# Second attention and gate stage: heads regrouped between engines, and other orders within a tile

## What was changed

Heads are grouped 6, 5, 5 instead of 5, 5, 6, and TensorE scores the groups in the order 1, 2, 0, so the group done head by head is scored last and has six heads. ScalarE makes the large exponentials of group 1 before and of group 2 between the casts `high(0)` and `high(1)`, and the head-by-head ones after both. VectorE's pieces of a step are put in a new order, GpSimd's `low(0)` moves behind the normalisation's small operations, and the halves of the scaling are 11 and 5 heads instead of 10 and 6. In the gate stage GpSimd makes the products of chunks 1, 2, 4, 5 and VectorE those of 0 and 3; the SiLU results have six buffers instead of three, and the order of ScalarE's and VectorE's pieces follows.

```diff
-    HG = [(0, 5), (5, 5), (10, 6)]
+    HG = [(0, 6), (6, 5), (11, 5)]
+    TURN = [2, 0, 1]
...
+    BY_POOL, BY_VECTOR = (1, 2, 4, 5), (0, 3)
... GpSimd, step3
                     scale_probs(0)
                     scale_probs(1)
-                    low(0)
...
                 if is_tile(i):
+                    low(0)
                     low(1)
... ScalarE, step3
+                if is_tile(s):
+                    exps(1)
                 if is_tile(i):
                     high(0)
                 if is_tile(s):
-                    exps_by_head()
+                    exps(2)
                 if is_tile(i):
                     high(1)
                 if is_tile(s):
-                    exps(1)
-                    exps(2)
+                    exps_by_head()
... ScalarE, gate stage
             def silus(g):
-                for m in range(3):
+                for m in range(NI):
                     silu(g, m)
-                copy_up(g, 1)
-                silu(g, 3)
-                silu(g, 4)
-                copy_up(g, 3)
-                silu(g, 5)
-                copy_up(g, 5)
+                    if m in BY_POOL:
+                        copy_up(g, m)
... VectorE, step3
-                if is_tile(s + 2):
-                    stats(n, "ln3", s + 2, st3)
-                if is_tile(s + 1):
-                    dve.wait_ge(n["x16_high"], s + 2)
-                    v.tensor_tensor(x16[:, 1, :], xn3, x16[:, 0, :], ALU.subtract).then_inc(n["x16_ready"], 1)
+                if is_tile(s):
+                    largest(1)
+                    shift(1)
                 if is_tile(j):
                     dve.wait_ge(n["attn3_out"], j + 1)
                     v.scalar_tensor_tensor(tile(j), banks[6 + j % 2][:, 0:D], unscale[:, 1:2], tile(j), ALU.mult, ALU.add)\
                         .then_inc(n["x_after_attn3"], 1)
                 if is_tile(s + 2):
+                    stats(n, "ln3", s + 2, st3)
+                if is_tile(j):
+                    dve.wait_ge(n["x_after_attn3"], j + 1)
+                    apart(dve)
+                    stats(n, "ln4", j, st4)
... the moments of ln3 and ln4 and the two additions of epsilon follow, then
                 if is_tile(s):
                     largest(2)
                     shift(2)
+                if is_tile(s + 1):
+                    dve.wait_ge(n["x16_high"], s + 2)
+                    v.tensor_tensor(x16[:, 1, :], xn3, x16[:, 0, :], ALU.subtract).then_inc(n["x16_ready"], 1)
+                if is_tile(s):
+                    largest(0)
+                    scale_largest()
                     sums(1)
                 if is_tile(s - 4):
                     (absolute maximum of xn4)
                 if is_tile(s):
                     sums(2)
                     reciprocals()
... VectorE, gate stage
             def hidden(g, more):
-                even_chunk(g, 0)
+                vector_chunk(g, 0)
                 if more:
                     quantise(g + 2)
-                if not isinstance(g, int) or g:
+                if g:
+                    largest_h(g - 1, NI - 2)
                     largest_h(g - 1, NI - 1)
-                even_chunk(g, 2)
-                for m in range(3):
-                    largest_h(g, m)
-                even_chunk(g, 4)
-                for m in range(3, NI - 1):
-                    largest_h(g, m)
+                largest_h(g, 0)
+                largest_h(g, 1)
+                vector_chunk(g, 3)
+                largest_h(g, 2)
+                largest_h(g, 3)
... TensorE, step3
                     pe.wait_ge(*landed("xT3_ready", s))
-                    scores(0)
                     scores(1)
                     scores(2)
+                    scores(0)
```

More of the change, by code:

```diff
@@ L60, in two_block_kernel @@
     GATE, UP = (1, 2, 6), (3, 4, 5)
+    SIL = 6
+    BY_POOL, BY_VECTOR = (1, 2, 4, 5), (0, 3)
     def chunk_pairs(j):
@@ L169, in two_block_kernel @@
         rec3s = col("rec3s", H)
-        nmx = col("nmx", 5)
-        nmu = col("nmu", 5)
+        nmx = col("nmx", 6)
+        nmu = col("nmu", 6)
         ve34, rs34 = col("ve34", 2), col("rs34", 2)
@@ L289, in two_block_kernel @@
         xqT = wk(NC * NT * P // 2).bitcast(BF16).rearrange("p (g t c n) -> p g t c n", g=NG, t=GT, c=NC)
-        sil = wk(3 * GW).rearrange("p (u t) -> p u t", u=3)
+        freed = xn4[:, :, :].rearrange("p t c -> p (t c)")
+        sil = [wk(GW) for _ in range(3)] + [freed[:, u * GW:(u + 1) * GW] for u in range(SIL - 3)]
         up_copy = wk(3 * GW).rearrange("p (u t) -> p u t", u=3)
@@ L327, in two_block_kernel @@
                   "xqT_ready_0", "xqT_ready_1", "gate_done", "up_done", "silu_ready", "up_copied",
-                  "h_even_ready", "h_odd_ready", "hmax_ready", "hmax_steps", "hmax_spread", "h_scale_steps",
+                  "h_pool_ready", "h_vector_ready", "hmax_ready", "hmax_steps", "hmax_spread", "h_scale_steps",
                   "h_integers", "h_widened_00", "h_widened_01", "h_widened_10", "h_widened_11",
@@ L420, in h_done @@
         def h_done(g, m):
-            return n4["h_odd_ready" if m % 2 else "h_even_ready"], g * (NI // 2) + m // 2 + 1
+            if m < 0:
+                g, m = g - 1, m + NI
+            by = BY_POOL if m in BY_POOL else BY_VECTOR
+            return n4["h_pool_ready" if by is BY_POOL else "h_vector_ready"], g * len(by) + by.index(m) + 1
         def xqT_ready(g):
@@ L669, in widen_x, with pool_chunks @@
                 nc.gpsimd.dma_start(qb[g % 2], q8[g % 2]).then_inc(x_widened(g)[0], 16)
-            def odd_chunks(g):
-                for m in range(1, NI, 2):
+            def pool_chunks(g):
+                for u, m in enumerate(BY_POOL):
+                    k = g * len(BY_POOL) + u
                     pool.wait_ge(n4["silu_ready"], NI * g + m + 1)
-                    pool.wait_ge(n4["up_copied"], g * (NI // 2) + m // 2 + 1)
-                    nc.gpsimd.tensor_tensor(hT[:, m, g * GW:(g + 1) * GW], sil[:, m % 3, :], up_copy[:, m // 2, :],
-                                            ALU.mult).then_inc(n4["h_odd_ready"], 1)
+                    pool.wait_ge(n4["up_copied"], k + 1)
+                    nc.gpsimd.tensor_tensor(hT[:, m, g * GW:(g + 1) * GW], sil[m], up_copy[:, k % 3, :],
+                                            ALU.mult).then_inc(n4["h_pool_ready"], 1)
                     if m == 1 and g + 2 < NG:
@@ L681, in _ @@
             for g in range(NG):
-                odd_chunks(g)
+                pool_chunks(g)
             for g in range(NG):
@@ L860, in silu @@
                 act.wait_ge(n4["gate_done"], NI * g + m + 1)
-                wait(act, *h_done(g, m - 3))
-                nc.scalar.activation(sil[:, m % 3, :], banks[GATE[m % 3]][:, :], ACT.Silu,
+                if g == 0 and m == 3:
+                    act.wait_ge(n4["x_integers"], 2)
+                if g:
+                    act.wait_ge(*h_done(g - 1, m))
+                nc.scalar.activation(sil[m], banks[GATE[m % 3]][:, :], ACT.Silu,
                                      scale=sgx[:, m:m + 1]).then_inc(n4["silu_ready"], 1)
             def copy_up(g, m):
+                k = g * len(BY_POOL) + BY_POOL.index(m)
                 act.wait_ge(n4["up_done"], NI * g + m + 1)
-                wait(act, *h_done(g, m - NI))
-                nc.scalar.activation(up_copy[:, m // 2, :], banks[UP[m % 3]][:, :], ACT.Copy, scale=sux[:, m:m + 1])\
+                wait(act, n4["h_pool_ready"], k - 2)
+                nc.scalar.activation(up_copy[:, k % 3, :], banks[UP[m % 3]][:, :], ACT.Copy, scale=sux[:, m:m + 1])\
                     .then_inc(n4["up_copied"], 1)
             def silus(g):
-                for m in range(3):
+                for m in range(NI):
                     silu(g, m)
-                copy_up(g, 1)
-                silu(g, 3)
-                silu(g, 4)
-                copy_up(g, 3)
-                silu(g, 5)
-                copy_up(g, 5)
-            act.wait_ge(n4["x_scale_steps"], 2)
+                    if m in BY_POOL:
+                        copy_up(g, m)
             for g in range(NG):
@@ L1188, in largest @@
                     h0, nh = HG[q]
-                    dve.wait_ge(n["scores3_done"], 3 * s + q + 1)
+                    dve.wait_ge(n["scores3_done"], 3 * s + TURN[q] + 1)
                     if q == 0:
@@ L1196, in scale_largest @@
                 def scale_largest():
-                    dve.wait_ge(n["max3_ready"], 3 * s + 1)
+                    dve.wait_ge(n["max3_ready"], 3 * s + TURN[0] + 1)
                     wait(dve, n["exp3_heads"], s)
@@ L1205, in shift @@
                         dve.wait_ge(n["P16_ready"], 2 * (s - 2) + q)
-                    dve.wait_ge(n["max3_ready"], 3 * s + q + 1)
+                    dve.wait_ge(n["max3_ready"], 3 * s + TURN[q] + 1)
                     v.tensor_tensor(es[s % 2][:, h0 * L:(h0 + nh) * L].rearrange("p (h k) -> p h k", h=nh),
@@ L1234, in step3 @@
                 if is_tile(s + 2):
```

(19 more changed lines are left out.)

## The program it belongs to

```python
x = x + attention0(layernorm(x)); x = x + ffn0(layernorm(x))
# second block
q = split_heads(layernorm(x) @ Wq); k = split_heads(ctx @ Wk); v = split_heads(ctx @ Wv)   # 16 heads
attn = softmax(einsum('bhqd,bhkd->bhqk', q, k) / sqrt(64) + mask)                          # 77 keys
x = x + merge(einsum('bhqk,bhkd->bhqd', attn, v)) @ Wo
xq = fake_quant(layernorm(x), clip_x)               # one scale: the maximum of |x| over the tensor
gate = xq @ weight_quant(w_gate).T                  # 256 -> 704
up = xq @ weight_quant(w_up).T
h = fake_quant(silu(gate) * up, clip_down)          # again one scale for the tensor
x = x + h @ weight_quant(w_down).T
```

## Where the time went without the edit

| | |
|---|---|
| median of 3 runs | 663.49 us (663.29 to 664.59) |
| profiled execution | 663.29 us, span 661.4 us |
| TensorE matmul busy | 554.0 us (84%) |
| VectorE busy | 502.2 us (76%) |
| ScalarE busy | 361.0 us (55%) |
| GpSimd busy | 358.7 us (54%) |
| busy from 440 to 480 us (40 us): TensorE, VectorE, ScalarE, GpSimd | 37.80, 32.84, 31.27, 34.91 us |
| busy from 580 to 600 us (20 us), same order | 17.05, 18.81, 16.48, 12.56 us |

### Profiler output for the unedited kernel

One profiled execution on the slowest core, in us unless ns is written; L12 is line 12 of the kernel. 1 busy time (PEld: TensorE's weight loads), 2 busy tenths in 40 slices (PEclk: granted clock), 3 DMA queues, 4 the chain that ended last, 5 costly groups with the idle time before them and its releaser, 6 DMA issues. The chain is left out here.

```text
span 661.4 us, 12295 instructions
## 1 busy us (share of the span) xinstructions
PE 554.0 (84%) x3492; PEld 399.9 (60%) x3492; DVE 502.2 (76%) x1454; ACT 361.0 (55%) x952; POOL 358.7 (54%) x520
## 2 busy tenths in 40 slices
PE   3874999999999999957898899999999974888396
PEld 2654877777778787834565666666666653323174
DVE  3585878878887887738888878888888864699666
ACT  1211343343334334336677877777777762687692
POOL 2011443443344345326777988888888882365431
PEclk9956999999999999969999999999999998899779
DMA  8900000000000000052566865565555742432098
GB/s 279 348 23 0 2 1 1 0 0 0 0 0 0 0 0 2 1 148 56 97 119 135 154 120 105 115 116 98 97 104 114 113 87 47 85 81 67 16 325 296
DMA packets 134473, 55.46 MB, mean 84 GB/s; under 512 B 117214, under 2 KB 130069, under 8 KB 134421
## 3 DMA queue, kind: packets, MB, share of 16 engines
q1 hardware_dynamic: 129573, 45.36, 31.4%
q0 software_dynamic: 3744, 9.31, 4.1%
q10 hardware_dynamic: 1104, 0.17, 0.1%
HBM read 12.88 MB, written 4.19 MB: 26 GB/s over the span
## 5 line engine op out<-in xcount | busy, mean ns | idle before, releaser
L1372 PE MATMUL bank<-arena,work 128*128 128x256 f16 (+2 forms) x1536 | 228.5, 302 | 34.3 <-DMA work<-work 34.1
L1372 PEld LDWEIGHTS bank<-arena,work 128*128 128x128 f16 x1536 | 149.1, 99 | 101.9 <-issue 18.8
L1372 PE MATMUL bank<-work 128*128 128x256 f32 (+5 forms) x704 | 136.1, 338 | 11.3 <-POOL work L588 8.4
L565 POOL TENSOR_TENSOR small<-small 128x1 f32<-128x1 f32 x64 | 35.1, 549 | 158.0 <-DVE small L1044 158.0
L1372 PEld LDWEIGHTS bank<-work 128*128 128x128 f32 (+1 forms) x704 | 100.0, 197 | 28.5 <-issue 9.8
L629 POOL TENSOR_TENSOR work<-work 128x770 f16<-128x770 f32 x64 | 86.9, 1357 | 2.5 <-ACT work L819 1.3
L620 POOL TENSOR_TENSOR work<-work,small 128x770 f32<-128x770 f32 x64 | 77.6, 1231 | 2.7
L819 ACT ACTIVATE work<-work 128x770 f16<-128x770 f32 x64 | 46.0, 719 | 52.3 <-POOL work L620 52.1
L802 ACT ACTIVATE work<-bank,small 128x77 f32<-128x77 f32 x160 | 63.7, 409 | 8.4 <-DVE small L1199 8.4
L1215 DVE TENSOR_REDUCE small<-work 128x5 f32<-128x385 f32 x64 | 37.7, 589 | 31.2 <-ACT work L811 31.1
L1192 DVE TENSOR_REDUCE small<-bank 128x5 f32<-128x385 f32 (+1 forms) x96 | 54.1, 564 | 3.2 <-PE bank L1372 3.2
(11 more groups left out here) (163 smaller groups left out, 1018.1 us busy)
## 6 DMA issues: line engine op xcount, KB each, us to landing
work<-work POOLq DMA_DIRECT2D x16, 384.0 KB, 4.3
x_sb<-in_x SPq DMA_DIRECT2D x4, 1024.0 KB, 12.1
out_x<-x_sb SPq DMA_DIRECT2D x8, 512.0 KB, 4.3
work<-work POOLq DMA_DIRECT2D x7, 256.0 KB, 2.3
work<-work SPq DMA_TRANSPOSE x104, 3.5
xn<-xn POOLq DMA_DIRECT2D x3, 384.0 KB, 3.5
arena<-in_L_xattn_Wk SPq DMA_DIRECT2D x1, 1024.0 KB, 9.7
arena<-in_L_xattn_Wq SPq DMA_DIRECT2D x1, 1024.0 KB, 11.4
```

Source lines behind the costliest of these rows:

```text
L565: nc.gpsimd.tensor_tensor(rs, ve, neghalf, ALU.pow).then_inc(n[tag + "_rstd"], 1)
L1372: return nc.tensor.matmul(o_, l, r, start=start, stop=stop)
```

## Timing with the edit

Run time went up by 7.2%.

The changed kernel takes 710.92 us (median of 4 runs, 709.52 to 713.85) beside 663.39 us for the kernel before on the same chip: the ratio is 1.0719, with a 95% interval of 1.0683 to 1.0756. That is slower by 47.5 us. The profiled execution took 710.91 us, its span is 709.0 us.

The account below looks back on a forecast made before the run. Two new loops in the second attention were to bound a tile at 8.1 us, +19 us over some 31 tiles; the gate stage saves about 4.5 us. The sum, +14.5 us, gave 678 us, range 665 to 685.

Parts of the forecast that it names:

- the first loop: Second attention: VectorE's work, ScalarE's six heads, then the reciprocal before the next tile's maximum; estimated at 8.0 us a tile.
- The step that failed: Second attention: 5.03 us of VectorE before the heads, about 0.4 us for waiting on results, heads 2.5 us.
- The second loop: Second attention: next input's remainder 0.45, transpose 2.6, first scores and mask 1.3, VectorE 3.8; estimated at 8.15 us.
- 31 tiles at one period: Second attention: 8.1 us a tile, 0.6 us more over some 31 tiles, adding 19 us.
- The gate stage: Gate stage: 6.78 us a group falls to 6.2 us, so 8 groups save about 4.5 us.
- The strongest way to the other side: Attention: neither new loop exceeds TensorE's 7.1 us; with the gate's saving the kernel ends at 647 us; faster 0.16.
- the shortened loop: Second attention: old 7.52 us loop through GpSimd's scaling, ScalarE and VectorE's sums; two large exponentials leave it.

## Review

### Why the prediction was wrong

The direction was right, and so were both new loops that it named: one through VectorE and ScalarE's heads, one through the transpose of the next tile's input. The time, 678 us with a range of 665 to 685, was far too low: the kernel takes 710.9 us. The main cause is that a small VectorE operation on the first loop is held until a GpSimd operation has ended, 1.5 us a tile instead of 0.23 us.

The step that failed is the size of one term in the loop of VectorE and the heads: the small scaling of the six maxima, which the heads wait for. The prediction took 5.03 us of VectorE's work from the reciprocal to the heads, with the scaling in it as it was in the kernel before (0.40 us), and about 0.4 us more for waiting on results: 5.43 us, and six heads at 2.5 us. Measured are 4.94 us up to the scaling, 1.56 us of scaling and 2.6 us of heads. The 0.40 us was read as the scaling's own time; that is 0.23 us, and the 0.40 us already held 0.2 us of waiting for the end of a GpSimd operation. The new order puts the scaling 0.26 to 0.34 us behind the start of GpSimd's low part of 847 columns, which lasts 1.79 us, and it takes 1.47 to 1.56 us in every steady tile, ending within 0.03 us of GpSimd's operation. The period came out at 9.1 instead of 8.1 us.

With the maxima read from PSUM and nothing else changed, the scaling took 0.22 us, the steady period 8.13 us, and the kernel 690.2 us instead of 710.9: this wait for GpSimd's operation, the block, is the largest single cause, 23.5 us of the 47.5 by the ratios to the kernel before. Taken away from a kernel in which GpSimd already makes the next input's remainder, it was worth 19 us (689.8 to 671.3 us).

The Trainium skill, SBUF — State Buffer, section Who interferes with whom, says that VectorE and GpSimd share one port pair of SBUF, that a scaling in a mode with two ports and a GpSimd operation exclude each other for the whole operation, that one with two inputs in SBUF contends with a GpSimd operation that reads SBUF, and that the first to issue wins. The trace agrees: 0.22 us from PSUM, and from SBUF 0.23 us where the scaling was first and 1.61 us where GpSimd was. Which mode the scaling ran in is shown by no row.

The second loop, through the transpose of the next tile's input, was sized well: the estimate was 8.15 us, and with the block gone it set the period at 8.13 us. In the changed kernel it was hidden under the longer loop. With GpSimd making the input's half-precision remainder, and earlier, the steady period was 7.55 us and the kernel took 671.3 us, 17 us less than with the block alone taken away. That takes this loop off the period and at the same time one operation of 0.33 us off VectorE's loop; by an estimate from the pieces, 4.94 + 2.95 = 7.89 us, the two share the 0.57 us a tile about as 0.24 to 0.33, and no run separates them.

What the prediction took as uniform, 31 tiles at one period, was not. The first ten tiles of the changed kernel lose 18.8 us against the kernel before, 1.9 us each, the other 21 lose 32.4 us, 1.5 us each, and 2.4 us are lost ahead of the first. Three of the early tiles have VectorE make the scales of a feed-forward weight at the head of its step, which puts up to 3.8 us on its loop: above their kernel's steady period they take 9.8 us in all, where they took 6.7 us before. The prediction has no term for them. The next input's remainder, which VectorE makes later in the same step, is then late as well: at the end of these three tiles TensorE waits 3.1, 5.8 and 5.8 us for its transpose (3.0, 4.0 and 4.2 us with the block gone), and each time its next products run at 1.2 GHz; the granted clock from 340 to 360 us is 0.83, where the kernel before has 1.00. Six first scores take 2.11 us then and 1.15 us at 2.4 GHz, and they now lie on the loop: with the block gone, the tile behind such a one took 9.23 us instead of 8.13. Behind 400 us, with the block gone, some tiles are of 8.3 to 9.1 us; in one of 9.12 us TensorE waited 1 us longer for the transpose, and why stays open. All this is read from the traces; no run leaves the weights' scales out.

With the block gone and the remainder made by GpSimd, the kernel is still at a ratio of 1.0109, where the gate stage's change alone gives 0.9881: 15 us. By the starts of the reciprocals in its trace, against the kernel before, 3.3 us of that lie ahead of the first (304.9 instead of 301.6 us), 5.7 us in the next ten tiles, 3.2 of them in the three with a weight's scales, and 5.9 us in the other 21. How much of this is clock and how much late transposes was not isolated.

The gate stage was taken from 6.78 to 6.2 us a group, 4.5 us in all. It fell to 5.98 us, and put on the kernel before alone the gate stage's change gave 656.8 us instead of 664.7, 7.9 us less with an interval of about ±1.9.

By the ratios the loss of 47.5 us is 23.5 (block) + 17 (remainder on VectorE, with the loop through the transpose) + 15 (what is left: uneven tiles and start) − 8 (gate stage). The 15 is the remainder of the others, so that the sum closes proves nothing. The terms come from runs in which one thing after the other was taken away, so another order of taking away would share them out differently, as the 19 us above show.

The strongest way to the other side that the prediction named, that the moved pieces run with less spacing and neither loop exceeds TensorE's 7.1 us, was not what happened: in the most favourable of the runs VectorE's loop was still 7.55 us.

### What to carry to other kernels

When heads or parts are moved from one engine to another, write down every closed loop through the program order of each engine, not only the one that the chain of waits shows: here the shortened loop (7.52 us) was no longer the longest; of two that had had slack, one closed at 9.1 us, or an estimated 7.9 us without the block, and the other at 8.13 us. Before a small VectorE operation is put on such a loop, look at what GpSimd starts at that moment; if its end coincides with the end of a GpSimd operation in the old trace, its duration there holds a wait; here an operand in PSUM removed it. A scaling of 768 elements lasted 1.5 us on the loop, and made the steady tile 9.1 instead of 8.13 us. And look at the tiles that carry extra work: what an engine does at the head of its step is paid in full once that engine's loop is the longest.

### What the runs showed that was not expected

- The same 128 x 6 scaling took 0.23 us or 1.61 us in one run, by whether it or GpSimd's operation started first; read from PSUM it took 0.22 us beside a running GpSimd operation.
- The remainder, an operation on 256 columns with both inputs in SBUF, took 0.42 us where no long GpSimd operation was ahead of it, 1.10 and 1.69 us where one had started before it; each time it ended 0.27 us behind that operation's end. It was expected only of the scaling.
- A scaling of a single column was not held: in the kernel before it started at 452.76 us, inside GpSimd's operation of 451.75 to 453.26 us, and took 0.15 us. A scaling of six columns, by constants as well, was held: in the kernel before it started at 334.91 us and ended at 335.21 us, GpSimd's operation at 335.18 us.
- A TensorE wait of 4.03 us was followed by products at half the rate (2.11 instead of 1.15 us for six), and with the first scores on the loop the tile behind was 1.1 us longer. The wait began with 3.8 us of VectorE's work on a weight's scales.
